# One-hot rows with two choices innermost in bf16, the maximum in two operations, and eight other orders of work, in a transformer layer with routed experts

## The diff under test

The one-hot rows are stored with two choices of a tile side by side as the innermost dimension, and all their operands are bf16 (numbers 0 to 31 of the experts, positions, names, row numbers); the indices and the positions are copied to bf16 first. The maximum over four choices becomes an operation of two halves and one of the remaining pair. `chosen` and `prob` have two buffers and a semaphore of their own, `mark` (one-hot rows and maximum) is taken out of `weigh`, and `place` is split into `name_rows` and `place_rows`. TensorE reads the tables of `fill` with a step of two elements. The other orders of work: of marking, weighing, choosing and collecting on VectorE; of the second pair of the first turn's rows in the last head (scores tile 3 instead of 2 on ScalarE and VectorE, 2 instead of 1 on TensorE); of one load of rows on SyncE; of rounded parts and of one norm on ScalarE; of output rows added beside gate products; of turns 5 and 6; of the statistics in the first late turn.

```diff
+    TWOS = TT * TOPK // 2
-    iota_e = sb("iota_e", [P, E])
+    iota_e = sb("iota_e", [P, E, 2], BF16)
-        place_hot = sb("place_hot", [P, TT * TOPK, C_SLOTS], BF16, of=table_ctx)
-        named_hot = sb("named_hot", [P, TT * TOPK, 2, E], BF16, of=table_ctx)
+        place_hot = sb("place_hot", [P, TWOS, C_SLOTS, 2], BF16, of=table_ctx)
+        named_hot = sb("named_hot", [P, TWOS, 2, E, 2], BF16, of=table_ctx)
-    iota_s = sb("iota_s", [P, C_SLOTS])
-    names = sb("names", [P, TURNS * TT * TOPK, 2])
+    iota_s = sb("iota_s", [P, C_SLOTS, 2], BF16)
+    names = sb("names", [P, 2, TURNS * TT * TOPK], BF16)
+    ei_b = sb("ei_b", [P, TWOS, 2], BF16)
+    pos_b = sb("pos_b", [P, TWOS, 2], BF16)
+    chosen_two = sb("chosen_two", [P, TT, E, 2], BF16)
-    prob = sb("prob", [P, TT, E])
+    prob = sb("prob", [P, 2, TT, E])
-    hot = sb("hot", [P, TT, TOPK, E], BF16)
-    chosen = sb("chosen", [P, TT, E], BF16)
+    hot = sb("hot", [P, TWOS, E, 2], BF16)
+    chosen = sb("chosen", [P, 2, TT, E], BF16)
-    dve_w, pe_c, dve_e = sem("dve_w"), sem("pe_c"), sem("dve_e")
+    dve_ch, dve_w, pe_c, dve_e = sem("dve_ch"), sem("dve_w"), sem("pe_c"), sem("dve_e")
+    LAST_HEAD_ROWS = {0: 0, 3: 2}
...
             two = slice(2 * h, 2 * h + 2)
             sp.dma_start(s_raw[:, two], shared_w[2].rearrange("(k p) i -> p k i", p=P)[:, two]).then_inc(in_d[h], 16)
         load_expert(1)
+        sp.wait_ge(pe_t, TT * 2)
+        load_rows(3)
         store_x(6)
         sp.wait_ge(act_s, 3)
         sp.wait_ge(pool_s, 2)
         load_expert(0)
-        sp.wait_ge(pe_t, TT * 2)
-        load_rows(3)
         store_a(0)
         sp.wait_ge(out_a[2], 16)
...
-        pool.iota(iota_s[:], [[1, C_SLOTS]], base=0, channel_multiplier=0,
+        pool.iota(iota_s[:], [[1, C_SLOTS], [0, 2]], base=0, channel_multiplier=0,
-        pool.iota(names[:, :, 0], [[0, TURNS * TT * TOPK]], base=1, channel_multiplier=1,
+        pool.iota(names[:, 0], [[0, TURNS * TT * TOPK]], base=1, channel_multiplier=1,
-        pool.iota(names[:, :, 1].rearrange("p (t k) -> p t k", k=TOPK), [[1, TURNS * TT], [0, TOPK]], base=0,
+        pool.iota(names[:, 1].rearrange("p (t k) -> p t k", k=TOPK), [[1, TURNS * TT], [0, TOPK]], base=0,
-            on_pool.wait_ge(dve_w, 2 * c + 2)
+            on_pool.wait_ge(dve_w, c + 1)
-            on_act.wait_ge(dve_w, 2 * c)
+            on_act.wait_ge(dve_w, c - 1)
-            act.activation(prob[:], p_r[:, :, 0], ACT.Sigmoid).then_inc(act_r, 1)
+            act.activation(prob[:, c % 2], p_r[:, :, 0], ACT.Sigmoid).then_inc(act_r, 1)
...
         act.copy(r_sb[:, :, HI], r_raw[:]).then_inc(act_s, 1)
         read_x(6, range(0, 2))
         sigmoid(0, 3)
-        for h in range(2):
-            two = slice(2 * h, 2 * h + 2)
-            act.wait_ge(in_d[h], 16)
-            act.copy(s_down[:, HI, two], s_raw[:, two]).then_inc(act_s, 1)
-        hi_hidden(0, 3)
+        hi_s_down(0)
         hi_t(1, 0)
         hi_t(1, 1)
         copy_l(0)
+        hi_hidden(0, 3)
         hi_t(1, 2)
         hi_t(1, 3)
+        hi_s_down(1)
         sigmoid_r(0)
         hi_t(2, 0)
...
-                read_x(7)
+                read_x(7, range(0, 3))
+            if u == 2:
+                read_x(7, range(3, 4))
-        hidden(3, 1)
+        sigmoid(3, 1)
+        hi_hidden(3, 1)
...
                 ro.then(dve.max_index(ei[:, j], e8[:, j], masked[:, j]))
             ro.settle()
 
+        def mark(c):
+
+            on_dve.wait_ge(pe_c, c - 1)
+            ro.step(dve.tensor_copy(ei_b[:].rearrange("p (t q) l -> p t (q l)", t=TT), ei[:, :, 0:TOPK]))
+            ro.step(tt(hot[:], ei_b[:].unsqueeze(2).to_broadcast([P, TWOS, E, 2]),
+                       iota_e[:].unsqueeze(1).to_broadcast([P, TWOS, E, 2]), ALU.is_equal))
+            of_tile = hot[:].rearrange("p (t q) e l -> p t q (e l)", t=TT)
+            ro.step(tt(chosen_two[:].rearrange("p t e l -> p t (e l)"), of_tile[:, :, 0], of_tile[:, :, 1], ALU.max))
+            tt(chosen[:, c % 2], chosen_two[:, :, :, 0], chosen_two[:, :, :, 1], ALU.max).then_inc(dve_ch, 1)
+
         def weigh(c):
 
-            on_dve.wait_ge(pe_c, c)
             on_dve.wait_ge(out_w[c % 2], 16 * (c // 2))
-            ro.step(tt(hot[:], ei[:, :, 0:TOPK].unsqueeze(3).to_broadcast([P, TT, TOPK, E]),
-                       iota_e[:].unsqueeze(1).unsqueeze(1).to_broadcast([P, TT, TOPK, E]), ALU.is_equal))
-            ro.step(dve.tensor_reduce(chosen[:], hot[:].rearrange("p t k e -> p t e k"), AX_X, ALU.max))
-            dve.nop().then_inc(dve_w, 1)
-            ro.step(tt(mask[:], chosen[:], prob[:], ALU.mult))
+            on_dve.wait_ge(dve_w, c)
+            on_dve.wait_ge(dve_ch, c + 1)
+            ro.step(tt(mask[:], chosen[:, c % 2], prob[:, c % 2], ALU.mult))
             ro.step(dve.tensor_reduce(wsum[:], mask[:], AX_X, ALU.add))
             ro.step(ts(winv[:], wsum[:], 1e-20, None, ALU.add))
             ro.step(dve.reciprocal(wsum[:], winv[:]))
             stt(out=dense[:, c % 2], in0=mask[:], scalar=ROUTED, in1=wsum[:].unsqueeze(2).to_broadcast([P, TT, E]),
                 op0=ALU.mult, op1=ALU.mult).then_inc(dve_w, 1)
 
-        def place(c):
-
-
-            i = slice(c * TT * TOPK, (c + 1) * TT * TOPK)
+        def name_rows(c):
+
+            named = names[:, :, c * TT * TOPK:(c + 1) * TT * TOPK].rearrange("p v (i l) -> p i v l", l=2)
             counts = p_c[:, 0:(TT + 1) * E].rearrange("p (t e) -> p t e", e=E)
             on_dve.wait_ge(pe_k, c)
             on_dve.wait_ge(pool_k, 3)
-            tt(named_hot[:], hot[:].rearrange("p t k e -> p (t k) e").unsqueeze(2)
-               .to_broadcast([P, TT * TOPK, 2, E]),
-               names[:, i].unsqueeze(3).to_broadcast([P, TT * TOPK, 2, E]), ALU.mult).then_inc(dve_e, 1)
+            for v in range(2):
+                ins = tt(named_hot[:, :, v], hot[:], named[:, :, v].unsqueeze(2).to_broadcast([P, TWOS, E, 2]),
+                         ALU.mult)
+            ins.then_inc(dve_e, 1)
             on_dve.wait_ge(pe_c, c + 1)
             ro.step(tt(pos[:], counts[:, 0:TT], taken[:].unsqueeze(1).to_broadcast([P, TT, E]), ALU.add))
             ro.then(tt(taken[:], taken[:], counts[:, TT], ALU.add))
-            ro.step(tt(tmp[:], hot[:], pos[:].unsqueeze(2).to_broadcast([P, TT, TOPK, E]), ALU.mult))
+            of_tile = hot[:].rearrange("p (t q) e l -> p t q l e", t=TT)
+            to_tile = tmp[:].rearrange("p t (q l) e -> p t q l e", l=2)
+            for q in range(TOPK // 2):
+                ro.then(tt(to_tile[:, :, q], of_tile[:, :, q], pos[:].unsqueeze(2).to_broadcast([P, TT, 2, E]),
+                           ALU.mult))
+            ro.settle()
             ro.step(dve.tensor_reduce(pos_k[:], tmp[:], AX_X, ALU.add))
-            tt(place_hot[:], pos_k[:].rearrange("p t k -> p (t k)").unsqueeze(2)
-               .to_broadcast([P, TT * TOPK, C_SLOTS]),
-               iota_s[:].unsqueeze(1).to_broadcast([P, TT * TOPK, C_SLOTS]), ALU.is_equal).then_inc(dve_e, 1)
+            ro.step(dve.tensor_copy(pos_b[:].rearrange("p i l -> p (i l)"), pos_k[:].rearrange("p t k -> p (t k)")))
+
+        def place_rows():
+
+            tt(place_hot[:], pos_b[:].unsqueeze(2).to_broadcast([P, TWOS, C_SLOTS, 2]),
+               iota_s[:].unsqueeze(1).to_broadcast([P, TWOS, C_SLOTS, 2]), ALU.is_equal).then_inc(dve_e, 1)
+
+        def place(c):
+            name_rows(c)
+            place_rows()
 
         def collect(c):
...
         for j in range(4):
             add_y(PAIRS, j)
         lo_hidden(0, 1)
+        add_y(PAIRS, 4)
         times(0, 2)
-        for j in range(4, 6):
-            add_y(PAIRS, j)
+        add_y(PAIRS, 5)
         lo_hidden(0, 2)
         for j in range(6, 8):
...
         choose_experts(0)
         lo_t(2, 2)
         lo_t(2, 3)
-        weigh(0)
+        mark(0)
         choose_groups(1)
+        choose_experts(1)
         add_shared(0, 0)
         add_shared(0, 1)
         place(0)
+        mark(1)
         add_shared(0, 2)
         add_shared(0, 3)
-        choose_experts(1)
+        weigh(0)
+        collect(0)
         weigh(1)
 
         for n, u in enumerate(EARLY[1:3], 1):
             choose_groups(u)
             times(n, 0)
-            if u == 2:
-                collect(0)
             place(u - 1)
             lo_hidden(n, 0)
             choose_experts(u)
             times(n, 1)
+            mark(u)
             weigh(u)
             lo_hidden(n, 1)
+            collect(u - 1)
             times(n, 2)
-            collect(u - 1)
             lo_hidden(n, 2)
             place(u)
             lo_t(u + 2, 0)
             lo_hidden(n, 3)
             lo_t(u + 2, 2)
             lo_t(u + 2, 3)
+            mark(u + 1)
             weigh(u + 1)
             for j in range(TT):
...
 
         choose_groups(6)
         times(3, 0)
-        place(5)
+        name_rows(5)
         lo_t(7, 0)
         lo_t(7, 1)
-        lo_hidden(3, 0)
+        place_rows()
         choose_experts(6)
```

(42 more changed lines are left out.)

## The program it belongs to

```python
scores = sigmoid(x @ router_w.T)
sc = scores + e_bias
group_scores = top_k(sc.reshape(T, 8, 4), 2)[0].sum(-1)
masked = where(mask of the top 3 groups, sc, 0)
topk_idx = top_k(masked, 4)[1]
topk_w = scores[topk_idx] / scores[topk_idx].sum(-1) * 2.5
# position of each (token, choice) within its expert; the first C=160 keep a slot
dest = expert * C + position
slots_token = zeros(E * C).at[dest].add(token)
out = zeros.at[slots_token].add(experts(x[slots_token]) * slots_w) + shared(x)
```

## Where the time went without the edit

| | before |
|---|---|
| median of three runs | 2778.7 us (2775.9 to 2780.51) |
| profiled execution | 2776.94 us |
| its span | 2775.2 us |
| TensorE busy | 2734.5 us (99%) |
| VectorE busy | 2179.6 us (79%) |
| ScalarE busy | 1407.4 us (51%) |
| GpSimd busy | 646.2 us (23%) |

### Profiler output for the unedited kernel

How to read it: one execution, slowest core, us unless ns; L and a number is a source line. 1 busy time by engine, 2 the same in 40 slices (tenths; PEclk the granted TensorE clock), 3 DMA queues, 4 the chain that set the end, 5 groups by cost and what they waited for, 6 DMA issues and landing times.

```text
span 2775.2 us, 41671 instructions
## 1 busy us (share of the span) xinstructions
PE 2734.5 (99%) x13008; PEld 2265.7 (82%) x13008; DVE 2179.6 (79%) x3165; ACT 1407.4 (51%) x2500; POOL 646.2 (23%) x658
## 2 busy tenths in 40 slices
PE   8999999999999999999999999999999989999998
PEld 7888888888888888888888888888887777888877
DVE  5888888888888888888888888888888778533346
ACT  5555555566555555655555557555554432244434
POOL 2121122122211221222222213111121110356520
PEclk9999999999999999999999999999999999999999
DMA  3111111113111111221111111211110231388953
GB/s 118 38 35 38 34 34 35 37 34 110 34 36 39 34 34 38 65 80 34 36 36 34 36 40 57 87 34 34 34 49 12 93 111 42 107 245 251 249 158 137
DMA packets 209638, 193.50 MB, mean 70 GB/s; under 512 B 14620, under 2 KB 162076, under 8 KB 209552
## 3 DMA queue, kind: packets, MB, share of 16 engines
q1 hardware_dynamic: 199056, 180.47, 20.5%
q0 software_dynamic: 10496, 12.02, 2.3%
HBM read 166.41 MB, written 36.18 MB: 73 GB/s over the span
## 4 chain that ended last, share of the span: by engine, by line
PE 89%; DVE 4%; DMA 3%; issue 2%; ACT 1%; POOL 0%; POOLq 0%; ACTq 0%; DVEq 0%; SPq 0%
PE banks L1719 37%; PE banks L1734 24%; PE banks L1757 12%; PE banks L1641 5%; PE banks L1690 3%; PE banks L1650 3%; DMA acc_rows<-rows_b,who 3%; PE banks L1744 2%; PE banks L1703 2%; DVE colsum L1279 1%; PE banks L1566 0%; POOL acc_rows L689 0%; PE banks L1677 0%; DVE neg_max L1264 0%; ACT rows_b L854 0%
## 5 line engine op out<-in xcount | busy, mean ns | idle before, releaser
L1719 PE MATMUL banks<-xt,w_sb 128*128 (+1 forms) x4608 | 1108.0, 389 | 6.4 <-DVE xt L1358 6.4
L915 ACT ACTIVATE rows_a<-banks,neg_max 128x1024 f32<-128x1024 f32 x512 | 572.5, 1118 | 893.0 <-DVE neg_max L1264 892.7
L1719 PEld LDWEIGHTS banks<-xt,w_sb 128*128 128x128 f32 x4608 | 866.2, 188 | 186.4 <-POOL w_sb L628 6.3
L1264 DVE TENSOR_REDUCE neg_max<-banks 128x1 f32<-128x1024 f32 x512 | 625.7, 1222 | 286.3 <-PE banks L1734 283.3
L1734 PE MATMUL banks<-qk 128*128 128x512 f32 x3072 | 780.9, 390 | 3.3 <-ACT rows_a L915 3.3
L1734 PEld LDWEIGHTS banks<-qk 128*128 128x128 f32 x3072 | 576.9, 188 | 124.9 <-issue 3.4
L1279 DVE SCALAR_TENSOR_TENSOR colsum<-rows_a,inv,colsum 128x1024 f32<-128x1024 f32 x448 | 586.3, 1309 | 18.8 <-DVE inv L1271 1.5
L628 POOL TENSOR_TENSOR w_sb<-raws,w_sb 128x512 fp32r<-128x512 f32 x192 | 258.0, 1344 | 1200.6 <-ACT w_sb L869 1200.6
L1757 PE MATMUL banks<-wo_sb,val 128*128 128x512 f32 x1536 | 372.1, 391 | 1.2 <-DVE y_sb L1314 1.2
L1757 PEld LDWEIGHTS banks<-wo_sb,val 128*128 128x128 f32 x1536 | 285.9, 188 | 67.8 <-DVE y_sb L1314 8.0
L633 POOL TENSOR_TENSOR wo_sb<-wo_raw,wo_sb 128x512 fp32r<-128x512 f32 x64 | 95.9, 1499 | 415.3 <-ACT wo_sb L875 415.3
(11 more groups left out here) (180 smaller groups left out, 2293.3 us busy)
## 6 DMA issues: line engine op xcount, KB each, us to landing
raws<-in_w_qkv SPq DMA_DIRECT2D x192, 256.0 KB, 2.8
wo_raw<-in_w_o SPq DMA_DIRECT2D x64, 256.0 KB, 2.8
y_sb<-in_x SPq DMA_DIRECT2D x32, 256.0 KB, 3.7
raw_own<-in_w_gate SPq DMA_DIRECT2D x16, 512.0 KB, 4.8
raw_own<-in_w_up SPq DMA_DIRECT2D x16, 512.0 KB, 5.2
raw_own<-in_w_down SPq DMA_DIRECT2D x16, 512.0 KB, 6.6
raws<-in_xT SPq DMA_DIRECT2D x25, 256.0 KB, 3.0
x_wide<-y_sb SPq DMA_DIRECT2D x24, 256.0 KB, 3.6
```

Of the source, the lines that this page charges most:

```text
L915: act.activation(ex[:, t % 2], p_s[:, t % 2], ACT.Exp, bias=neg_max[:, t % 2], accum_out=rowsum[:, t % 2]).then_inc(act_e, 1)
L1264: dve.tensor_reduce(neg_max[:, t % 2], p_s[:, t % 2], AX_X, ALU.max, negate=True)\
L1719: ins = pe.matmul(p_g[:, g % 2], w_sb[:, a, r, c], xt_part(batch_par, b, c, half * NB, NB), start=(c == 0 and (a, b) == PASSES[0]), stop=( ...
```

## A guess before measuring

TensorE, busy 99% of the span, was taken to set the end, but to wait on VectorE in the routing stage. Table waits 6 us, clock 5.2 us and low parts 1.5 us made 12.7 us less: 2766 us, from 2757 to 2774.

## Measured

Change in run time: -0.22%.

The changed kernel takes 2770.49 us (median of 8 runs, 2768.46 to 2773.6) where the kernel before takes 2777.45 us (8 runs): a ratio of 0.9978, 95% interval 0.9969 to 0.9987, so 3.6 to 8.6 us faster. The profiled execution took 2768.49 us, its span is 2766.7 us. One of the twelve executions of the third experiment's kernel took 3937.1 us at a granted clock of 0.653; it counts in that kernel's median (2771.37 us without it) and not in its ratio.

What follows compares the result with a forecast made beforehand.

Steps and rivals of the forecast that it cites:

- three terms: Routing stage: 6 us from waits for the collected table, 5.2 us of clock behind it, 1.5 us from low-part waits.
- 1.5 us of the 3.9 us: TensorE's 3.9 us of waits for low parts of transposed rows: 1.5 us saved, the second pair being split later.
- the 5.2 us of clock: Two 20 us stretches around TensorE's first table wait, at clock 0.83 and 0.91: 3.4 and 1.8 us of full speed regained.
- Two thirds of the 8.9 us: TensorE's waits for the collected table before counts in the routing stage: 6 us saved by collecting earlier on VectorE.
- The estimate of VectorE's work: Routing on VectorE: place operation loses about 1.4 us, the maximum perhaps 0.5 us, some 15 us in eight turns.
- The rival: TensorE's eight fills: 1.22 us each doubles, losing 9.8 us; without VectorE savings, 2784 us. Slower was given 0.05.
- This should reach the end: Expert stage behind routing runs on TensorE without gaps, so the 12.7 us saved should shorten the kernel to 2766 us.

Runs made afterwards that it cites:

- the third experiment's kernel: The changed kernel with all orders of work as before, keeping bf16 pairs, two maxima, second buffers and semaphore: 2772.99 us, ratio 0.9977 to the kernel before.

## Looking back

### Why the prediction was half right

It forecast 2766 us, 12.7 us less, from 2757 to 2774 us. Measured were 2770.49 us, and a ratio of 0.9978 (0.9969 to 0.9987), by which it is 6.1 us less. Direction and range held; the sum was twice too large, and two of its three terms did not come.

- **The main cause of the gain: shorter VectorE operations and earlier work on VectorE's queue.** With every order of work as before, the bf16 pairs and the two maxima alone gave a ratio of 0.9977 (0.9965 to 0.9988), 6.4 us; with the positions, slot numbers and names put back to f32 in that kernel it was 0.9996 (0.9985 to 1.0008), so the gain is in the operations' length. Pairs and orders together, without the one move in the last head (a pair of rows transposed and split later), gave 0.9957 (0.9940 to 0.9973), 11.9 us: the other orders are worth about 5.5 us by the difference of these two ratios, whose intervals overlap at the edge. TensorE's idle time between the first transposes in the last head and the experts shows the same parts: 16.5 us before, 12.6 with the pairs alone, 6.1 with the other orders too, 10.7 with the move as well, which is the changed kernel. Which of the other orders did it was not tried one by one. The parts overlap: with the place operation back in f32 under all the new orders the idle time was 11.7 us, only 1.0 us more, in a kernel whose tiles had moved.
- **Why only 6.1 us were left: the move in the last head costs about as much as the other orders give.** Transposing the second pair of the first turn's rows one scores tile later, alone in the kernel before, made it slower: 1.0012 (1.0001 to 1.0023), 3.3 us, with 3.7 us more idle time of TensorE. With it taken back out of the changed kernel the gain is the 11.9 us above, and the idle time 4.5 us less. The row that shows it is TensorE's wait of 3.7 us for the low part of these rows before the first shared product; the output tile behind it starts 25.23 us after the first transposes instead of 21.40.
- **The step that failed first: "1.5 us of the 3.9 us" of waits for low parts were to be saved by splitting the second pair later.** The sign was wrong. The old wait of 2.0 us in the head was exchanged for waits of 3.7, 2.0 and 1.2 us, since the first shared product needs the low part of the pair that was put off, and VectorE has other work of the head to do ahead of it: the rounded part of these rows was done at 2147.60 us, VectorE took up the low part at 2150.70, behind a maximum, an addition and a sum.
- **The step that failed second: the 5.2 us of clock.** The stretch of 20 us with the long wait did go from 0.83 to 1.00, but the next one went from 0.91 to 0.74 and the one ahead from 1.00 to 0.91: in the first two together 5.2 us of full speed are missing, before and after alike. Over the whole stage, summed over slices of 1 us, 10.3 us were missing before and 8.5 after, 1.7 us less, and TensorE's busy time in it fell by only 0.3 us. That the clock falls because of the waits was the premise; the rows do not bear it out as a price per wait. In the changed kernel a wait of 1.5 us at 2348.9 us left the clock at 1.00, and before the change the stretch from 2300 to 2320 us was at 0.91 with TensorE busy for all of its 20 us.
- **Two thirds of the 8.9 us of waits for the collected table were counted; all of it went.** No such wait was left among those listed. This is due to the orders: with the place operation at its old length under the new orders it did not come back, and with the short operations under the old orders 6.9 us of it stayed. The new orders have a price: VectorE now waits 6.6 us for the tables that it collects (0.8 before), and TensorE 1.5 us for a copy of the logits, a wait that all profiled kernels with the new orders have and none with the old.
- **The estimate of VectorE's work came out, its total by luck:** some 15 us less, 14.8 us measured. The two operations that it counted were sized rightly: the place operation, which builds the one-hot rows of the positions, lost 1.34 us of 2.83, the maximum 0.45 us of 1.03. What it left out cancels: over eight turns the one-hot rows of the experts and of the names took 5.8 us less, the two copies to bf16 and the product for the positions, now in two halves, 5.0 us more. The Trainium skill, "VectorE: DVE Perf Modes", section "What auto-detection actually checks", says that a two-source operation takes two elements per cycle only where every tensor is 16-bit with a step of one, forward or backward. The trace agrees: 2560 elements took 1490 ns with all operands bf16 and 2825 ns with f32 inputs and a bf16 output; and the last maximum, which reads bf16 with a step of two, took 293 ns for 128 elements where the one before it, in whole runs, took 292 ns for 256.
- **The rival, a fill twice as long because TensorE reads every second value, did not come:** 32 products took 1.40 us instead of 1.38.
- **"This should reach the end"** held: behind the experts nothing was given back. In the profiled pair that part even shrank by 3.1 us, from 366.64 to 363.50 us, but that belongs to the one profile of the kernel before: in four other kernels with the old order of the statistics it is 361.85 to 364.05 us long, with the wait for a load that this order exposes anywhere from 0.6 to 2.6 us (4.7 before), and with that order put back alone the ratio was the same (0.9979).

The exact price of the move in the head stays open: 3.3 us by the move alone, 5.8 us by its undoing, each with an interval of some 3 us or more to either side.

### What to carry to other kernels

When a change moves many pieces of work at once, price each move by the first consumer behind the moved work, not only by the wait that it takes away: the second pair of rows was needed by a product two scores tiles later, and the wait that was saved came back longer. A short operation can pay on a queue that is busy ahead of several small waits even if no single wait goes away: here it took 3.9 us off TensorE's idle time and left most of the waits for the table. Don't book the clock lost after a wait as gained once the wait is gone: here the first stretch of 20 us won 3.4 us of full speed back and the next lost 3.4 us more.

### What the runs showed of the hardware that was not expected

With one tile 128 bytes larger, which moves the tiles allocated behind it, the attention's products took longer at the same granted clock of 1.00. The products of the projections, 1100 to 2100 us, first in the changed kernel and then with the tile enlarged (busy, mean ns):

```profile
L1756 PE MATMUL banks<-xt,w_sb 128*128 x2139 | 513.9, 389 | 0.0
```

```profile
L1756 PE MATMUL banks<-xt,w_sb 128*128 x2107 | 519.5, 395 | 0.0
```

The kernel was 1.6% slower than the changed one by the two ratios (1.0140 and 0.9978), far more than anything else measured here, and 41.9 us of that lie in the attention. That the position of the tiles is the cause was not tested by itself; the same kernel also had longer operations on VectorE, but the attention holds none of them.

A small copy on VectorE can stand still beside GpSimd. Of the eight casts of the indices to bf16 in the changed kernel seven took about 0.17 us. The first took 1.92 us, over the whole time in which GpSimd wrote the slot numbers:

```profile
2211.53 1.92 DVE L1183 CAST ei_b<-ei 128x16 bf16<-128x16 uint32 x1
2211.56 1.86 POOL L727 IOTA iota_s<- 128x320 bf16 x1
```

That writing took 0.26 us before, for 160 numbers in f32. With only the move in the head, or only the order of the statistics, put back, the first cast took 1.91 and 1.92 us. With all orders as before, and the same cast at another moment, no cast took over 0.18 us. What the collision costs the end was not tried.

The time of one kernel spreads by more than this change gains, and the granted clock with it. Of 23 executions of the kernel before, the one of 2771.94 us had a mean granted clock of 0.996 and the one of 2786.32 us 0.991: by an estimate from these two figures, 0.005 of 2780 us is 14 us, about as much as lies between the two. So a single profile can mislead by several us, as the one with the move undone did.
